# Keys and values of a second layer projected ahead, during a routing step, and a deeper ring of inner tiles in its dense feed-forward

## The edit

Layer 1's k and v depend only on the context and on two weights. They are now computed inside the balanced routing: after each of its count matmuls TensorE does one piece of this (`aside`), alternately the k projection of a batch with the transposes of the next one's context, and the v projection. ScalarE copies the results out of PSUM, and they are stored in DRAM. TensorE's loop over the experts is unrolled for it. Layer 1's attention loads k and v of each batch from DRAM and has no context, no `cT`, no k or v projection; its table `AT` is laid anew, and VectorE copies the odd heads where it copied the even ones. In the dense feed-forward stage the ring has four inner tiles and the lag is two, as in the expert stage, and two pieces of VectorE's work between the tiles change places. Layer 0's attention and expert stage keep their work.

```diff
+        self.k_kept = nc.dram_tensor("k_kept", [B, P, DT * S], F32, kind="Internal").ap()
+        self.v_kept = nc.dram_tensor("v_kept", [B, P, QT * H * 2 * DK], F32, kind="Internal").ap()
...
-def attention(nc, sh, layer, slot=None, rows=None):
+def attention(nc, sh, layer, slot=None, rows=None, kept=None):
...
+    if kept:
+        AT = dict(moments=0, aggregate=1, normalise=2, yT=3, q=5, back0=7, back1=9, heads=11, out=13)
...
-    ON_DVE = [h for h in range(H) if h % 2 == 0]
+    ON_DVE = [h for h in range(H) if h % 2 == (1 if kept else 0)]
...
+                def load_kv(n, par):
+
+                    if not fixed(n) or n >= 2:
+                        sp.wait_ge(pv_done, (n - 1) * GROUPS)
+                    sp.dma_start(kT[par][:].rearrange("p t s -> p (t s)"),
+                                 kept[0][bass.ds(n, 1)].rearrange("o p c -> p (o c)")).then_inc(loaded_kv[par], 16)
+                    sp.dma_start(v[par][:].rearrange("p t h k -> p (t h k)"),
+                                 kept[1][bass.ds(n, 1)].rearrange("o p c -> p (o c)")).then_inc(loaded_kv[par], 16)
+
+                if not kept:
+                    load_in(0, 0)
+                for k in w:
+                    to = q_of[1]["qk".index(k)] if k in "qk" else w[k]
                     sp.dma_start(to[:], d[name + "W" + k].rearrange("(t p) n -> p t n", p=P)).then_inc(loaded_w, 16)
-                load_in(1, 1)
+                if not kept:
+                    load_in(1, 1)
                 if not causal:
+                    load_kv(0, 0)
                     for h in range(RING):
                         load_bias(0, h)
...
                             if h == 1 and ahead:
                                 store_x(b + 1, 1 - par)
-                    if inputs:
+                            elif h == QUAD and ahead:
+                                load_kv(b + 1, 1 - par)
+                    elif inputs:
...
-                def scores_of_quad(b, par, h):
+                def scores_of_quad(b, half, par, h):
 
                     if h == 0:
                         read(pe, "q", b - 1)
-                        read(pe, "k", b - 1)
...
-                pe.wait_ge(loaded_w, 4 * 16)
-                pe.wait_ge(w_ordered, 2 * DT * DT)
-                pe.wait_ge(ones_set, 2)
-                transpose_in("cT", -1, 0, 0)
+                pe.wait_ge(loaded_w, len(w) * 16)
+                pe.wait_ge(w_ordered, len(w) // 2 * DT * DT)
+                if not kept:
+                    pe.wait_ge(ones_set, 2)
+                    transpose_in("cT", -1, 0, 0)
                 transpose_in("yT", -1, 0, 0)
                 project("q", -1)
-                project("k", -1)
-                project_v(-1)
+                if not kept:
+                    project("k", -1)
+                    project_v(-1)
...
         with nc.Block() as block:
+            @block.sync
+            def _(sp):
+                def load_ctx(b):
+                    sp.dma_start(ctx_in[b % 2][:], ctx_dram[b]).then_inc(loaded_ctx[b % 2], 16)
+
+                for b in range(2):
+                    load_ctx(b)
+                sp.dma_start(raw_k[:], sh.dram["L1_xattn_Wk"].rearrange("(t p) n -> p t n", p=P)).then_inc(loaded_w, 16)
+                sp.dma_start(w["v"][:], sh.dram["L1_xattn_Wv"].rearrange("(t p) n -> p t n", p=P)).then_inc(loaded_w, 16)
+                for b in range(B):
+                    if b + 2 < B:
+                        sp.wait_ge(c_turned, b + 1)
+                        load_ctx(b + 2)
+                    sp.wait_ge(k_read, b + 1)
+                    sp.dma_start(sh.k_kept[b], kT[b % 2][:].rearrange("p t s -> p (t s)")).then_inc(k_stored[b % 2], 16)
+                    sp.wait_ge(v_read, b + 1)
+                    sp.dma_start(sh.v_kept[b], v[b % 2][:].rearrange("p t h k -> p (t h k)")).then_inc(v_stored[b % 2], 16)
+                for i in range(2):
+                    sp.wait_ge(k_stored[i], B // 2 * 16)
+                    sp.wait_ge(v_stored[i], B // 2 * 16)
+
+            @block.scalar
+            def _(act):
+                def copy_c(b):
+                    act.wait_ge(c_turned, b + 1)
+                    if b >= 2:
+                        act.wait_ge(v_projected, b - 1)
+                    act.activation(cT[b % 2][:].rearrange("p c s -> p (c s)"), p_c[:], ACT.Copy).then_inc(c_read, 1)
+
+                act.wait_ge(digits_set, len(ROUNDS) + 4)
+                copy_c(0)
+                for b in range(B):
+                    if b + 1 < B:
+                        copy_c(b + 1)
+                    act.wait_ge(k_projected, b + 1)
+                    if b >= 2:
+                        act.wait_ge(k_stored[b % 2], b // 2 * 16)
+                    act.activation(kT[b % 2][:].rearrange("p c s -> p (c s)"), p_k[:], ACT.Copy).then_inc(k_read, 1)
+                    act.wait_ge(v_projected, b + 1)
+                    if b >= 2:
+                        act.wait_ge(v_stored[b % 2], b // 2 * 16)
+                    act.activation(v[b % 2][:, :, :, 0:DK].rearrange("p t h k -> p (t h) k"),
+                                   p_v[:].rearrange("p (g k) -> p g k", k=DK), ACT.Copy).then_inc(v_read, 1)
+
             @block.gpsimd
             def _(pool):
+                for i in range(2):
+                    pool.memset(v[i][:, :, :, DK:2 * DK], 1.0).then_inc(digits_set, 1)
                 for r, (low, bits) in enumerate(ROUNDS):
                     pool.iota(digits[:, r, 0:2 ** bits - 1], [[1, 2 ** bits - 1]], base=1,
                               channel_multiplier=0).then_inc(digits_set, 1)
                 pool.memset(all_ones[:], 1.0).then_inc(digits_set, 1)
                 pool.memset(ones16[:], 1.0).then_inc(digits_set, 1)
+                pool.wait_ge(loaded_w, 32)
+                for c in range(DT):
+                    for m in range(DT):
+                        pool.tensor_copy(w["k"][:, c, m * P:(m + 1) * P].rearrange("p (r a d) -> p a r d", a=2, d=DK),
+                                         raw_k[:, c, m * P:(m + 1) * P].rearrange("p (a r d) -> p a r d", a=2, d=DK)
+                                         ).then_inc(w_ordered, 1)
 
             @block.tensor
             def _(pe):
-                pe.wait_ge(digits_set, len(ROUNDS) + 2)
+                pe.wait_ge(digits_set, len(ROUNDS) + 4)
+
+                def turn_c(b):
+                    pe.wait_ge(loaded_ctx[b % 2], (b // 2 + 1) * 16)
+                    if b:
+                        pe.wait_ge(c_read, b)
+                    for t in range(QT):
+                        for c in range(DT):
+                            last = pe.transpose(p_c[:, c * S + t * P:c * S + (t + 1) * P],
+                                                ctx_in[b % 2][:, t, c * P:(c + 1) * P], sh.ident[:])
+                    last.then_inc(c_turned, 1)
+
+                def project_k(b):
+                    pe.wait_ge(c_read, b + 1)
+                    if b:
+                        pe.wait_ge(k_read, b)
+                    for m in range(DT):
+                        for c in range(DT):
+                            last = pe.matmul(p_k[:, m * S:(m + 1) * S], w["k"][:, c, m * P:(m + 1) * P],
+                                             cT[b % 2][:, c, :], start=(c == 0), stop=(c == DT - 1))
+                    last.then_inc(k_projected, 1)
+
+                def project_v(b):
+                    if b:
+                        pe.wait_ge(v_read, b)
+                    for t in range(QT):
+                        for c in range(DT):
+                            last = pe.matmul(p_v[:, t * D:(t + 1) * D], cT[b % 2][:, c, t * P:(t + 1) * P],
+                                             w["v"][:, c, :], start=(c == 0), stop=(c == DT - 1))
+                    last.then_inc(v_projected, 1)
+
+                def aside(i):
+
+                    b = i // 2
+                    if i % 2:
+                        project_v(b)
+                    elif b < B:
+                        if b + 1 < B:
+                            turn_c(b + 1)
+                        project_k(b)
+
+                PER_ROUND = len(ROUNDS) + 1
 
                 def expert(e):
                     def total(n, rhs, width):
 
                         pe.wait_ge(counted, e * PER_E + (n + 1))
                         pe.matmul(p_count[:, 0:width], ones16[:], rhs, start=True, stop=True).then_inc(count_summed, 1)
+                        if n < PER_ROUND:
+                            aside(e * PER_ROUND + n)
 
                     total(0, count[:, 0:1], 1)
                     for r, (low, bits) in enumerate(ROUNDS):
...
                     pe.matmul(p_ahead[:, 0:NT], sh.before[:], equal[:], start=True, stop=True).then_inc(ranked, 1)
                     pe.matmul(p_tiles[:, 0:NT], sh.ones[:], equal[:], start=True, stop=True).then_inc(ranked, 1)
 
-                with pe.Fori(0, E - 1) as e:
+                pe.wait_ge(w_ordered, DT * DT)
+                turn_c(0)
```

(81 more changed lines are left out.)

## The computation

```python
x = x + _L0_xattn_ref(_layernorm(x), ctx_1024, ctx_1024, ...)      # 16 heads of 16, causal
x = x + _L0_ffn_ref(_layernorm(x), ...)                            # 8 experts, balanced assignment
x = x + _L1_xattn_ref(_layernorm(x), ctx_1024, fside, ...)         # attention and dense feed-forward
x = x + _L1_ffn_ref(_layernorm(x), ...)                            # 8 experts, top 2

# in _L1_xattn_ref
q = split(x_q @ Wq.T)
k = split(x_kv @ Wk.T)
v = split(x_kv @ Wv.T)
scores = jnp.einsum('bhqd,bhkd->bhqk', q, k) / math.sqrt(DK) + bias
p = jax.nn.softmax(scores, axis=-1)
o = jnp.einsum('bhqk,bhkd->bhqd', p, v)
x = x_q + o @ Wo.T
h = jax.nn.gelu(layer_norm(x, g1, be1) @ W1.T + b1, approximate=False)
x = x + h @ W2.T + b2
return layer_norm(x, g2, be2)

# in _L0_ffn_ref, balanced_assignment: each expert takes its best C = T // E of the free tokens
for e in range(E):
    s = jnp.where(taken, -jnp.inf, scores[:, e])
    _, idx = jax.lax.top_k(s, C)
```

## Where the time went without the edit

| | before |
|---|---|
| device time, median of 3 | 3901.57 us (3898.74 to 3902.38) |
| profiled execution's own time | 3896.04 us |
| its span in the profile | 3894.3 us |
| TensorE matmul busy | 3126.8 us, 80% |
| VectorE busy | 2539.6 us, 65% |
| ScalarE busy | 2125.3 us, 55% |
| GpSimd busy | 805.7 us, 21% |
| mean granted TensorE clock | 0.886 |

### Its profile

How to read it: one execution, slowest core, us unless ns; L and a number is a source line. 1 busy time by engine, 2 the same in 40 slices (tenths; PEclk the granted TensorE clock), 3 DMA queues, 4 the chain that set the end, 5 groups by cost and what they waited for, 6 DMA issues and landing times. The chain is left out here.

```text
span 3894.3 us, 83893 instructions
## 1 busy us (share of the span) xinstructions
PE 3126.8 (80%) x24298; PEld 2505.2 (64%) x24299; DVE 2539.6 (65%) x9489; ACT 2125.3 (55%) x4547; POOL 805.7 (21%) x949
## 2 busy tenths in 40 slices
PE   7999999967102999889999999958888773999991
PEld 5666666646101888766667666647777671788881
DVE  5666676669786444367777777757777649344446
ACT  6777777766001555467777777744333444344440
POOL 0000000014003111011111111113333225555550
PEclk9999999985555999999999999989999855999995
DMA  1000000002001222155556555520000022222227
GB/s 45 22 22 22 17 22 22 17 14 70 6 0 68 85 87 92 41 177 178 176 176 179 173 179 174 179 86 12 17 22 17 28 88 87 68 74 74 73 70 284
DMA packets 265550, 315.65 MB, mean 81 GB/s; under 512 B 20640, under 2 KB 241696, under 8 KB 264992
## 3 DMA queue, kind: packets, MB, share of 16 engines
q1 hardware_dynamic: 237584, 251.24, 20.5%
q0 software_dynamic: 19200, 52.45, 4.4%
q10 hardware_dynamic: 8592, 10.09, 0.7%
HBM read 252.24 MB, written 61.47 MB: 81 GB/s over the span
## 5 line engine op out<-in xcount | busy, mean ns | idle before, releaser
L585 ACT ACTIVATE att_probs<-att_probs,att_negmax 128x256 f32<-128x256 f32 (+1 forms) x2048 | 848.6, 473 | 163.4 <-DVE att_negmax L739 163.0
L518 PE MATMUL att_probsT_ps<-ident,att_probs 128*128 128x128 f32 x3584 | 559.8, 284 | 45.2 <-ACT att_probs L585 45.0
L518 PEld LDWEIGHTS att_probsT_ps<-ident,att_probs 128*128 128x128 f32 x3584 | 398.7, 142 | 239.6 <-issue 131.1
L1651 ACT ACTIVATE ffn_h<-ffn_h_ps,ffn_b 128x512 f32<-128x512 f32 x256 | 176.4, 689 | 439.1 <-PE ffn_h_ps L1598 439.1
L1737 DVE TENSOR_TENSOR ffn_hT_low<-ffn_h,ffn_hT_high 128x512 fp32r<-128x512 f32 x256 | 200.6, 788 | 328.6 <-ACT ffn_hT_high L1656 328.4
L739 DVE CUSTOM_DVE_ANT_0 att_probs<-att_scores,att_bias 128x256 f32<-128x256 f32 x1024 | 385.1, 420 | 22.6 <-issue 22.6
L750 DVE COPY att_probsT<-att_probsT_ps 128x384 f32<-128x384 f32 (+1 forms) x512 | 317.8, 621 | 78.7 <-PE att_probsT_ps L518 78.7
L1609 PE MATMUL ffn_o_ps<-ffn_w_high,ffn_hT_high 128*128 128x256 f32 x1024 | 298.7, 292 | 85.5 <-DVE ffn_hT_low L1737 70.5
L593 ACT ACTIVATE att_probsT<-att_probsT_ps 128x384 f32<-128x384 f32 (+1 forms) x512 | 275.3, 538 | 162.9 <-PE att_probsT_ps L518 162.5
L739 DVE CUSTOM_DVE_ANT_0 att_probs<-att_scores,att_mask 128x128 f32<-128x128 f32 (+1 forms) x1024 | 316.6, 353 | 25.1 <-issue 25.0
L391 POOL TENSOR_TENSOR att_vareps<-att_meanvar,eps 128x2 f32<-128x2 f32 x64 | 12.3, 192 | 1413.4 <-DVE att_meanvar L677 1413.4
(11 more groups left out here) (269 smaller groups left out, 7199.4 us busy)
## 6 DMA issues: line engine op xcount, KB each, us to landing
att_bias<-in_fside_Bx16xSxS SPq DMA_DIRECT2D x512, 256.0 KB, 2.9
att_ctx<-in_ctx SPq DMA_DIRECT2D x64, 256.0 KB, 3.0
ffn_raw_w<-in_L_ffn_w SPq DMA_DIRECT2D x16, 1024.0 KB, 6.6
combine_row<-rows_out SPq DMA_DIRECT2D x32, 512.0 KB, 11.0
x_res<-in_x SPq DMA_DIRECT2D x32, 256.0 KB, 3.1
rows_in<-L0rows_z SPq DMA_DIRECT2D x32, 256.0 KB, 2.1
rows_out<-ffn_o SPq DMA_DIRECT2D x16, 512.0 KB, 3.3
x_kept<-x_res SPq DMA_DIRECT2D x32, 256.0 KB, 3.1
```

Source lines behind the costliest of these rows:

```text
L518: last = pe.transpose(p_t[h % 2][:, to:to + P], probs[:, h % RING, at:at + P], sh.ident[:])
L585: last = act.activation(out, out, ACT.Exp, bias=negmax[:, h % RING, t:t + 1], scale=-1.0)
L1651: act.activation(h[:, f % 2, :], p_h[f % 2][:], ACT.Gelu_apprx_tanh if moe else ACT.Gelu, bias=b1[j // 2 if moe else 0][:, f:f + 1]).then_ ...
```

## Expected

TensorE was taken to set attention's pace, waits for inner tiles the feed-forward's, and VectorE's chain the routing's end. 3901.6 - 140 (attention) - 62 (feed-forward) + 30 (routing) = 3730 us, range 3690 to 3790.

## Timing with the edit

The kernel now needs 3.7% less time.

The changed kernel took 3754.22 us, the median of 4 runs (3751.43 to 3758.1), against 3900.15 us (3894.03 to 3902.38) for the kernel before: a ratio of 0.9629, 95% interval [0.9612, 0.9646], 146 us less. The profiled execution took 3755.88 us, with a span of 3754.0 us and a mean granted clock of 0.911.

What follows compares the result with a forecast made beforehand.

Steps and rivals of the forecast that it cites:

- Attention: Layer 1's attention: 28.0 us a batch falls to 23.6, 4.4 saved 32 times, 140 us off.
- The transfers: Layer 1's attention: larger k and v loads raise the DMA share from 0.59 to 0.75, which eight bias tiles should bear.
- The feed-forward: Dense feed-forward: TensorE waits for inner tiles; a block falls from 29.9 to 26 us, 62 us off in 16 blocks.
- VectorE's 22.7 us a block: Dense feed-forward: VectorE's 22.7 us were taken to bound a block after the change; 26 us expected.
- VectorE's longer pieces: Dense feed-forward, in the slower case: they eat the ring's gain; that whole case gives 3977 us, chance of slower 0.03.
- The routing: Balanced routing: k and v work moved beside VectorE's chain fits at full clock; 30 us added in all.
- a clock that would be half for part of the stretch: Routing: granted clock 0.50 should rise under the added work for much of the stretch; 25 us put in.
- the weights: Routing: 5 us more until the weights are loaded and reordered.
- the 2.2 us a round: Routing, clock staying at half: a k share takes 5.4 us, 2.2 too long in 32 rounds, 70 us.
- a v share: Routing: a v share takes 1.6 us at full clock and fits TensorE's idle 3.25 us a round.
- a k share with its transposes: Routing: a k share with transposes takes 2.7 us at full clock and fits TensorE's idle 3.25 us a round.

## Looking back

### Why the prediction was right in direction and near in size

**The main cause.** The kernel is 146 us faster for two reasons, and the routing gives 7.6 us back. The larger one, 104 us, is that TensorE, which set the pace of layer 1's attention, lost 3.9 us of busy time a batch to a stage where it stood idle (36 of the 104 us need the new order of VectorE's jobs as well). With only about that much TensorE work put back into the attention, 3.7 us a batch, the kernel took 3878.86 us, 125 us more than the changed one; the attention stage went from 790.5 to 908.6 us, where the kernel before had 894.4. The smaller, 41 us, is the deeper ring with the longer lag in the dense feed-forward. With the ring of two and the lag of one back, and the exchanged pieces kept, the kernel took 3880.17 us, 126 us more, as the exchange does harm without them.

**Attention: mechanism right, term too large.** The prediction put 4.4 us a batch, 140 us; measured were 3.25 us, 104 us. Two parts share the miss of 1.15 us a batch about evenly. The prediction took off 4.5 us of work, the sum of the durations of single matmuls; these overlap (before, 1800 to 2400 us, they add up to 620 us in 559 us of busy time), and the busy time fell by 3.9 us (26.1 to 22.2). And it left 2.0 us idle, with the 1.4 us gone in which TensorE waited for the context; it now idles 2.5 us a batch, 2.2 of them in waits for ScalarE's exponents, where the context's wait had been. Removing the wait that shows did not remove the idle time: with VectorE busy 0.86, ScalarE 0.83 and TensorE 0.90 of the stretch, the next wait stood right behind.

**Attention: a part not priced.** The prediction said nothing of the heads whose copies went from the even to the odd ones. With the even heads back on VectorE the kernel took 3797.2 us, 43 us more; with the table undone too, 3793.78 us. With the old schedule the work taken away is worth 68 us of the attention's 104, and the other 36 came with the new one, in which the table without the swap brought nothing. Whether the swap would have paid in the kernel before was not run. With TensorE's work put back under the new schedule the stage took 908.6 us, no less than the 894.4 before, which suggests that it pays only once TensorE has less to do.

**The transfers.** The prediction held that a DMA share of an estimated 0.75 is borne. Measured was 0.71, and the kernel without 30 of the 32 loads of k and v took 3755.74 us against 3754.22. This step held.

**The feed-forward: mechanism right, term too large.** The prediction read the stage as a wait for the inner tiles, and TensorE's wait for their low halves did fall, from 5.0 to 2.6 us a block. Forecast were 26 us a block and 62 us in all; measured were 27.1 us a block and 41 us in the stage. VectorE's 22.7 us a block were read as work. About 5.8 of them are waits inside instructions: two-input additions over 128x1024 took 3.4 and 3.3 us beside GpSimd's and 1.2 us apart from them. The trace of the kernel before had it already (count, shortest, median and longest ns): the two lines are the same form of instruction, and only the second stands beside GpSimd.

```profile
L1510 DVE TENSOR_TENSOR ffn_r<-ffn_r,ffn_g x16: 1210/1212/1225, 2658.3 to 3096.1; 128x1024 f32<-128x1024 f32 x16
L1514 DVE TENSOR_TENSOR ffn_r<-ffn_r,ffn_be x16: 1218/3416/3422, 2665.2 to 3097.4; 128x1024 f32<-128x1024 f32 x16
```

With GpSimd's three instructions cut to 8 columns the kernel took 3706.15 us, 48 us less than the changed one, and a block 24.2 us. The prediction named "VectorE's longer pieces" only as a way to a slower kernel. Cutting the last of them in two changed nothing (3757.75 us): the low half that came into its place was held in turn, and TensorE waited longer for its output banks. The Trainium skill, SBUF — State Buffer, Who interferes with whom, states the rule: a VectorE instruction with two SBUF inputs contends with a GpSimd instruction that reads SBUF; the lock on the shared ports is exclusive, and the order of issue decides which of the two blocks. The trace of the changed kernel agrees: GpSimd's addition ran from 2701.44 us to 2704.17 us, VectorE's addition of be2 started behind it at 2701.84 us and ended at 2705.26 us, 1.1 us after GpSimd's, where alone it takes 1.22.

```profile
2701.44 2.73 POOL L1663 TENSOR_TENSOR ffn_z<-ffn_z,ffn_be 128x1024 f32<-128x1024 f32 x1
2701.84 3.42 DVE L1663 TENSOR_TENSOR ffn_r<-ffn_r,ffn_be 128x1024 f32<-128x1024 f32 x1
```

**The routing: term too large.** The prediction put in 30 us, 25 for a clock that would be half for part of the stretch and 5 for the weights. Measured were 7.6 us to the end of the routing. The first count came 4.6 us later, while the weights are loaded and reordered; 4.7 us were added between first and last count matmul; and 1.7 us were won behind the last. The step that was too dark is the clock. It rose from 0.50 to full with the first k share and stood at a mean of 0.96 from 1000 to 1220 us. That one share at half clock held the next count by 2.0 us, near the 2.2 us a round that the prediction feared for all 32; four later shares, behind a pause of 2.8 us at the end of an expert, were slow too but held theirs by 0.6 us or less. At full clock a v share took 1.97 us where 1.6 were put in (the prediction's own rows give 49.9 / 25 = 2.0), and a k share with its transposes 2.5 us where 2.7 were put in. Both fit into VectorE's 3.45 us round, with 0.97 us to spare after the longer one. They do not fit behind the last count of an expert, where the next sum followed after 1.2 us, and the prediction left this place out: VectorE waited 7.1 us there in seven experts, and TensorE's next matmuls, now at full clock, gave 4.3 of them back (VectorE's wait for them fell from 6.5 to 2.2 us). The stretch from there to the first scores of layer 1 was 3.3 us shorter, 2.8 of them between the layer's first gather of rows and its first scores, where two weights and two projections are gone; the prediction did not have this.

The errors partly cancel, which is luck: attention 36 us and feed-forward 21 us too hopeful, the routing 22 us too dark and 3 us of gain left out, so that 32 us remain of 57. The stages are compared in one profiled execution each, and that of the kernel before took 3896.04 us, 5.5 less than the 3901.57 us from which the forecast started. So 3730 us were forecast and 3754 us came.

### What to carry to other kernels

Work that depends on inputs alone belongs into a stage where its engine idles; whether it fits is read from the idle time between two dependent steps, at the shortest such place as well as at the usual one, and the price at both clock levels should be put beside it. After a bottleneck engine is relieved, look again at how the second one's jobs fall between the steps: copies and side jobs in the same slots cost 43 us here against taking turns. Before an engine's busy time is taken as a bound, compare the mean duration of the same form of instruction in different places: 1.2 against 3.4 us is waiting, and what stands beside it is what has to move.

### What the runs showed of the hardware that was not expected

- TensorE's granted clock came back quickly and mostly stayed. Four transposes took 1.09 us at 990.46 us, eight matmuls 3.53 us at 993.26 us (1.2 GHz), and eight matmuls 1.97 us at 996.66 us (2.4 GHz), after TensorE had stood idle for most of 9 us. With TensorE then busy 0.68 of the time (149.87 of 220 us), in pieces with idle stretches of mostly 1 to 1.5 us, the mean clock was 0.96. Six idle stretches of 2.8 to 2.9 us stood between the experts; behind four of them eight matmuls took 3.1 to 3.8 us, behind the other two 1.97 us or less.
- GpSimd's multiplications and additions over 128x1024 held VectorE's instructions with two SBUF operands until they were through: 2.22, 3.42 and 3.29 us where the same forms take 0.69, 1.21 and 1.21 us. Three GpSimd instructions in a row held one VectorE instruction each. An instruction that shared a block with them but reads PSUM, `ffn_r<-ffn_o_ps,x_res`, had 409 to 425 ns in all 64 cases; it did not stand beside them in the stretches read here, so whether it would be held is open.
- 222 GB/s at a DMA share of 0.71 beside three engines that are 0.83 to 0.90 busy did not lengthen the stage by a measurable amount: 790.5 us with the loads of k and v and 790.6 us without.
